# First attention pass of a four-layer graph network: sums of logits moved to TensorE, filler products, and 68 instead of 72 units of rows kept in the build

## What was changed

`spread_parts` now clears a range of PSUM with a product of zeros and adds the three bf16 parts of each tile into the same 8 columns with 12 products where there were 4. The node values are now a_dst - bound and 0.2 * a_dst - bound; the table of rows has 0.2 * a_src beside a_src, so 104 columns where there were 100. `add_sources` adds both source logits to the same PSUM columns with an f32 product by the identity. VectorE then takes the larger of the two sums with one reduce and caps it. Three small operations of VectorE per group are gone, and the order of its other work in the slot is another. TensorE makes three products of zeros with 256 columns in each slot (`keep_busy`). KEPT_BUILD is 68 where it was 72.

```diff
-T0 = D + H0
+T0 = D + 2 * H0
-KEPT_BUILD = LBODIES + 4
+KEPT_BUILD = LBODIES
...
-            project(0, w0, D + 2 * H0)
+            project(0, w0, D + 3 * H0)
...
+                mm(ps[:, 1 + q % 2, 0:GROUP * 2 * H0], zero_bf[:, :], zero_bf[:, 0:GROUP * 2 * H0], start=True, stop=False,
+                   skip_group_check=True)
                 for t in range(GROUP):
-                    m = mm(ps[:, 1 + q % 2, t * PARTS0:(t + 1) * PARTS0], onehot_t[:, t, :],
-                           qparts[0][:, bass.ds(w[t], PARTS0)], start=True, stop=True)
-                m.then_inc(spread[q], 1)
+                    for n in range(3):
+                        mm(ps[:, 1 + q % 2, t * 2 * H0:(t + 1) * 2 * H0], onehot_t[:, t, :],
+                           qparts[0][:, n * 2 * H0:][:, bass.ds(w[t], 2 * H0)], start=False, stop=False, skip_group_check=True)
+
+            def add_sources(q, j):
+
+                pe.wait_ge(fetched[q], j)
+                mm(ps[:, 1 + q % 2, 0:GROUP * 2 * H0].rearrange("p (j c) -> p j c", j=GROUP), ident[:, :],
+                   gath0[:, q * GROUP:(q + 1) * GROUP, D:T0], start=False, stop=True, skip_group_check=True).then_inc(spread[q], 1)
...
+            def keep_busy(n):
+
+                for _ in range(n):
+                    mm(ps[:, 4, 0:2 * P], zero_bf[:, :], iota2[:, :], start=True, stop=True)
+
             def slot0(q, i, last=False):
 
                 c, ic = (q + 2, i) if q < 2 else (q - 2, i + 1)
+                loaded = (i + 1) * 16 if last else pe.snap(i * 16 + 16)
                 if not (last and q >= 2):
                     turn(c, ic, ic)
+                if q < GROUPS - 1:
+                    add_sources(q + 1, loaded)
+                elif not last:
+                    add_sources(0, pe.snap(i * 16 + 32))
+                keep_busy(3)
                 pe.wait_ge(msgs[q], i + 1)
                 sums(q, i, D + H0 + 1, lambda t: msg[:, q, t, 0:D + H0 + 1])
                 if not (last and q >= 2):
...
+            chain(v.tensor_scalar(w0[:, D + H0:T0], w0[:, D:D + H0], SLOPE, None, ALU.mult))
...
-            chain(v.tensor_copy(guard, hv))
+            chain(v.scalar_tensor_tensor(out=guard, in0=a_dst, scalar=SLOPE, in1=hv, op0=ALU.mult, op1=ALU.subtract))
+            chain(v.tensor_tensor(a_dst, a_dst, hv, ALU.subtract))
...
-                    dve.wait_ge(fetched[q], g)
                     dve.wait_ge(spread[q], i + 1)
-                    parts = ps[:, 1 + q % 2, 0:GROUP * PARTS0].rearrange("p (j k c) -> p j c k", j=GROUP, k=3)
-                    dst = dvals[:, q % 2, :, :]
-                    v.tensor_reduce(dst, parts, AX, ALU.add).then_inc(link[q][0], 1)
+                    lg = logit[:, q % 2, :, 0:H0]
+                    v.tensor_reduce(lg, ps[:, 1 + q % 2, 0:GROUP * 2 * H0].rearrange("p (j k c) -> p j c k", j=GROUP, k=2), AX,
+                                    ALU.max).then_inc(link[q][0], 1)
+                    if old:
+                        add(p, 0, pi, w, width)
+                    dve.wait_ge(link[q][0], i + 1)
+                    v.tensor_scalar(lg, lg, WINDOW, None, ALU.min).then_inc(logits[q], 1)
                     if old:
                         make_onehots(p, pn + p * GROUP)
-                    dve.wait_ge(link[q][0], i + 1)
-                    lg = logit[:, q % 2, :, 0:H0]
-                    v.tensor_tensor(lg, gath0[:, q * GROUP:(q + 1) * GROUP, D:D + H0], dst[:, :, 0:H0], ALU.add).then_inc(link[q][1], 1)
-                    if old:
-                        add(p, 0, pi, w, width)
-                    dve.wait_ge(link[q][1], i + 1)
-                    v.scalar_tensor_tensor(out=lg, in0=lg, scalar=SLOPE, in1=lg, op0=ALU.mult, op1=ALU.max).then_inc(link[q][2], 1)
-                    if old:
-                        add(p, 1, pi, w, width)
-                    dve.wait_ge(link[q][2], i + 1)
-                    v.tensor_tensor(lg, lg, dst[:, :, H0:2 * H0], ALU.subtract).then_inc(link[q][3], 1)
-                    if old:
-                        add(p, 2, pi, w, width)
-
-                    dve.wait_ge(link[q][3], i + 1)
-                    v.tensor_scalar(lg, lg, WINDOW, None, ALU.min).then_inc(logits[q], 1)
-
-                    if old:
-                        add(p, 3, pi, w, width)
+                        for t in range(1, GROUP):
+                            add(p, t, pi, w, width)
                     messages(q, i, H0, C0, 0, gath0)
```

More of the change, by code:

```diff
@@ L155, in gnn_stack @@
         tab96 = tab[:, 0:NB * D].rearrange("p (w c) -> p w c", w=NB)
-        tab100 = tab[:, 0:NB * T0].rearrange("p (w c) -> p w c", w=NB)
+        tab104 = tab[:, 0:NB * T0].rearrange("p (w c) -> p w c", w=NB)
         tab192 = tab[:, :].rearrange("p (w c) -> p w c", w=NB)
@@ L182, in gnn_stack @@
         eps = sb("eps", [P, 1])
-        w0 = sb("w0", [D, D + 2 * H0])
+        w0 = sb("w0", [D, D + 3 * H0])
         w1 = sb("w1", [D + 1, D])
@@ L203, in gnn_stack @@
         msg = sb("msg", [P, GROUPS, GROUP, PITCH])
-        dvals = sb("dvals", [P, 2, GROUP, 2 * H0])
         logit = sb("logit", [P, 2, GROUP, H2])
@@ L433, in store_table @@
                     sp.dma_start(dram[:, c * PB:(c + 1) * PB, :], view[:, c * PB:(c + 1) * PB, :]).then_inc(s_table, 16)
-            store_table(0, tab100)
+            store_table(0, tab104)
             sp.wait_ge(s_ready, READY["sort"])
@@ L830, in _ @@
                 spread_parts(q, 0, q * GROUP)
+            add_sources(0, 16)
             with pe.Fori(0, ITERS - 1, 1) as i:
@@ L1235, in _ @@
             project(0, take0)
-            a_src, a_dst, guard = tab100[:, :, D:T0], there[:, :, 0:H0], there[:, :, H0:]
+            a_src, a_dst, guard = tab104[:, :, D:D + H0], there[:, :, 0:H0], there[:, :, H0:]
             chain(v.tensor_reduce(gmax[:, 0, :], a_src.rearrange("p w h -> p h w"), AX, ALU.max))
@@ L1277, in _ @@
             dve.wait_ge(s_wrap, 64)
-            htab = tab100[:, :, 0:D]
+            htab = tab104[:, :, 0:D]
             by_head = tmp[:, :, :].rearrange("p w (h c) -> p w h c", h=H0)
@@ L1297, in _ @@
                     dve.wait_ge(mx_gathered, (s + 1) * 16)
-                    v.tensor_copy(mx_wide_sb, bc(gath[:, 0, D:T0], P)).then_inc(mx_wide, 1)
+                    v.tensor_copy(mx_wide_sb, bc(gath[:, 0, D:D + H0], P)).then_inc(mx_wide, 1)
                     dve.wait_ge(mx_across, s + 1)
@@ L1554, in _ @@
             chain(v.memset(msg[:, :, :, D + H0:D + H0 + 1], 1.0))
+            for q in range(GROUPS):
+                for n in (1, 2):
+                    dve.sem_inc(link[q][n], ITERS)
             ready("listed")
@@ L1563, in body0 @@
             def body0(i, first):
-                g = (i + 1) * 16 if first else dve.snap((i + 1) * 16)
                 now = i * BODY if first else dve.snap(i * BODY)
```

## The computation

```python
h = (x @ W).reshape(n, HEADS, C_HEAD)
a_src = jnp.einsum('nhc,hc->nh', h, att_src)
a_dst = jnp.einsum('nhc,hc->nh', h, att_dst)
e = a_src[src] + a_dst[dst]
e = jnp.where(e > 0, e, NEG_SLOPE * e)          # NEG_SLOPE = 0.2
m = jax.ops.segment_max(e, dst, num_segments=n)
ex = jnp.exp(e - m[dst])
s = jax.ops.segment_sum(ex, dst, num_segments=n)
alpha = ex / (s[dst] + 1e-16)
msg = h[src] * alpha[:, :, None]
out = jax.ops.segment_sum(msg, dst, num_segments=n)
...
```

## The kernel as it stood

| | |
|---|---|
| time, median of 3 runs | 6468.08 us (6460.73 to 6468.43) |
| profiled execution, its own time | 6465.39 us |
| span of the profile | 6463.6 us |
| mean granted TensorE clock | 0.824 |
| busy: PE, PEld | 5063.9 us (78%), 4359.9 us (67%) |
| busy: DVE, ACT, POOL | 4585.0 us (71%), 2330.6 us (36%), 3259.0 us (50%) |
| first attention pass, its reduces | 1352.6 to 2464.0 us |

### One profiled run, no edit

How to read it: one execution, slowest core, us unless ns; L and a number is a source line. 1 busy time by engine, 2 the same in 40 slices (tenths; PEclk the granted TensorE clock), 3 DMA queues, 4 the chain that set the end, 5 groups by cost and what they waited for, 6 DMA issues and landing times.

```text
span 6463.6 us, 158718 instructions
## 1 busy us (share of the span) xinstructions
PE 5063.9 (78%) x44050; PEld 4359.9 (67%) x44051; DVE 4585.0 (71%) x13303; ACT 2330.6 (36%) x4186; POOL 3259.0 (50%) x3314
## 2 busy tenths in 40 slices
PE   2112888869999993999788888888888859998997
PEld 2111777758888882777677777777777747776775
DVE  6885999968888888665666666666666666655665
ACT  1001888845555563000444444444444430001000
POOL 5778777776667730000277777777777720000000
PEclk7555999955555555999899999999999969998998
DMA  4223888855555541888344444444444428885886
GB/s 87 68 71 77 291 291 289 291 155 150 148 149 150 148 121 51 268 267 261 103 118 118 117 117 117 117 117 117 117 118 117 118 66 268 267 261 174 267 268 202
DMA packets 758655, 1069.21 MB, mean 165 GB/s; under 512 B 346603, under 2 KB 488587, under 8 KB 758477
## 3 DMA queue, kind: packets, MB, share of 16 engines
q1 hardware_dynamic: 588210, 679.98, 35.1%
q0 software_dynamic: 131200, 245.76, 16.9%
q10 hardware_dynamic: 39168, 142.62, 5.4%
HBM read 831.94 MB, written 235.96 MB: 165 GB/s over the span
## 4 chain that ended last, share of the span: by engine, by line
POOL 39%; PE 27%; issue 16%; DVE 14%; DVEq 3%; ACT 1%; DMA 1%; SPq 0%; POOLq 0%; ACTq 0%
POOL gath L638 24%; POOL kept_rows L628 14%; PE ps L843 14%; PE ps L861 10%; DVE acc L1125 6%; DVEq L378 2%; PE ps L667 2%; DVE onehot L1104 1%; DVE logit L1584 1%; DVE logit L1588 1%; PE ps L656 1%; DVE dvals L1579 1%; DVE logit L1597 1%; DVE logit L1592 1%; POOL tab L615 0%
## 5 line engine op out<-in xcount | busy, mean ns | idle before, releaser
L628 POOL DMA_INDIRECT kept_rows<-table,src_s x1616 | 1642.6, 1016 | 582.9 <-issue 490.8
L638 POOL DMA_INDIRECT gath<-table,src_s x1616 | 1546.6, 957 | 548.7 <-issue 492.4
L714 PE MATMUL ps<-msg,onehot_f 128*128 128x101 f32 (+1 forms) x6464 | 1318.1, 368 | 128.8 <-DVE msg L1559 120.8
L714 PEld LDWEIGHTS ps<-msg,onehot_f 128*128 128x128 f32 x6464 | 1173.1, 272 | 250.5 <-DVE msg L1559 231.8
L843 PE MATMUL ps<-qp,tab 128*128 128x288 bf16 x6120 | 844.7, 287 | 141.9 <-DVEq L1096 141.5
L952 ACT ACTIVATE onehot_f<-onehot 128x512 f32<-128x512 bf16 x808 | 884.7, 1095 | 0.0
L1642 DVE TENSOR_REDUCE msg<-ps 128x96 f32<-128x288 f32 x1473 | 664.8, 451 | 307.3 <-issue 164.2
L1125 DVE TENSOR_TENSOR acc<-acc,ps 128x101 f32 (+1 forms) x3232 | 827.9, 256 | 57.6
L843 PEld LDWEIGHTS ps<-qp,tab 128*128 128x128 bf16 x6120 | 600.4, 98 | 296.5 <-issue 142.2
L1745 DVE TENSOR_TENSOR tab<-gath,ps 128x384 f32<-128x384 f32 x404 | 223.8, 554 | 787.8 <-DMA gath<-table,src_s 779.9
L956 ACT ACTIVATE msg<-logit 128x16 f32<-128x16 f32 (+1 forms) x808 | 179.8, 222 | 1616.9 <-DVE logit L1759 1131.7
(11 more groups left out here) (262 smaller groups left out, 6524.1 us busy)
## 6 DMA issues: line engine op xcount, KB each, us to landing
tab<-alist SPq DMA_DIRECT2D x612, 320.0 KB
alist<-tmp ACTq DMA_DIRECT2D x272, 512.0 KB
tab<-alist SPq DMA_DIRECT2D x528, 256.0 KB
fetch<-kept_rows SPq DMA_DIRECT2D x202, 400.0 KB
gath<-fetch SPq DMA_DIRECT2D x404, 200.0 KB
eattr<-in_edge_attr SPq DMA_DIRECT2D x1616, 48.0 KB
onehot_f<-alist SPq DMA_DIRECT2D x153, 288.0 KB, 3.2
onehot_f<-alist SPq DMA_DIRECT2D x132, 256.0 KB, 3.6
```

What stands on the lines that cost most here:

```text
L628: pool.indirect_dma_start(kept_rows[:, n % 2, t, :], None, table[0], bass.IndirectOffsetOnAxis(ap=src_s[:, s:s + 1], axis=0)).then_inc(gat ...
L638: pool.indirect_dma_start(gath[:, q * GROUP + j, 0:2 * D], None, table[1], bass.IndirectOffsetOnAxis(ap=src_s[:, s:s + 1], axis=0)).then_i ...
L714: m = mm(ps[:, 6 + q % 2, t * PITCH:t * PITCH + width], onehot_f[:, q, t, :], source(t), start=True, stop=True)
```

## On the chip

The kernel now needs 0.73% less time.

| | before | after |
|---|---|---|
| time, median | 6468.08 us | 6416.41 us (6416.23 to 6423.79, 3 runs) |
| ratio, 95% interval | | 0.9927 [0.9905, 0.995] |
| span of the profile | 6463.6 us | 6414.6 us |
| mean granted TensorE clock | 0.824 | 0.907 |
| reduces of the first pass, first and last start | 1352.6, 2464.0 us | 1329.2, 2432.9 us |

A forecast was written before the change was run, and what follows sets the result against it. The prediction took VectorE to bound the first attention pass before the change and TensorE after it, at 2.65 us a group. Its sum was 6468 - 40 (pass) - 28 (start) = 6400 us, 8 times in 10 between 6345 and 6540.

The forecast's parts named there:

- the earlier start of the pass: Before the first attention pass: four units of eight GpSimd gathers less, 40 us of wait, a third hidden, so 28 us.
- The chain of VectorE: First attention pass before the change: VectorE sets the pace, 2.75 us for each of 404 groups, busy 88% of the time.
- VectorE's slot: First attention pass after the change: VectorE needs about 2.05 us a group, so TensorE becomes the limit.
- the 0.55 forecast: First attention pass: three small operations and part of the reduce leave VectorE's slot, an estimated 0.55 us a group.
- the gain of the body: First attention pass: TensorE's 2.65 us a group makes 10.6 us a body against 11.0; 101 bodies give back 40 us.
- bounds for products with register addresses: TensorE's slot in the first attention pass: twelve such products take 0.68 to 1.30 us at the full clock.
- GpSimd isn't the new limit: First attention pass: GpSimd's 10 us a unit stays below 10.6 us a body.
- unbroken work should hold the upper level: First attention pass: TensorE's clock, 0.52 before, reaches 1.00 for a moment already, and unbroken work should hold it there.
- The risk that the prediction named for the lower level throughout: First attention pass: with TensorE's clock at the lower level throughout, the cost would be hundreds of microseconds.
- The prediction's unfavourable case: First attention pass: small products at 1.30 us, clock partly falling, 3.0 us a group, 6540 us; slower overall given 0.39.

## Looking back

### Why the prediction was right in the total, and where its terms were off

The forecast was 6400 us, the measurement 6416 against 6468 before. The main cause is the earlier start of the pass, worth 26 us when nothing else was changed; the work moved off VectorE shortened the pass by 7.7 us.

**The earlier start is half of the gain, and it was sized right.** The prediction took 28 us for four units of rows less before the pass. With this one constant changed in the kernel before, the time fell from 6465.55 to 6439.71 us, 26 us; with it put back in the changed kernel the time rose from 6416 to 6450 us, of which the first reduce's place explains 18. In the traces before and after, the wait from the end of the setup to the first reduce fell from 36.5 to 8.8 us, 27.7 us. It was a wait for GpSimd's gathers, for the most part with all other engines standing still.

**The chain of VectorE was the limit, and taking work from it moved the limit to TensorE.** The prediction had VectorE's slot at about 2.05 us after the change and TensorE's at 2.65. TensorE's measured 2.57 us within a body, and VectorE waited for it at 399 of 404 groups. That TensorE's lower clock wasn't the old limit was shown apart: the kernel before, with 68 units and six products of zeros added to each group, had TensorE at the full clock and no shorter a pass, 1113.5 against 1111.1 us, and in 1000 us of it TensorE's sums waited 242 times for VectorE's messages, 84 us. VectorE's slot after the change was never the limit in a run, so its 2.05 us stays an estimate; its busy time fell by 0.47 us a group, near the 0.55 forecast.

**The step that failed is the gain of the body.** It said 10.6 us a body against 11.0, so 40 us in 101 bodies. It set 2.65 us for each of four slots against an average before that had the border of two bodies in it (2.59 us within a body, 2.95 at its border). After the change TensorE's slot is 2.57 us within a body and 3.06 at the border, which makes (2432.9 - 1329.2) / 403 x 4 = 10.95 us a body by the first and last of VectorE's 404 reduces. The reduces span 7.7 us less than before, not 40. What took up the gain were twelve small products, which spread the node values to the edges and have their columns from registers. Each needs a register operation on TensorE's queue, about 0.12 us after the one before, and at the upper clock the sums of 0.88 us ahead of them hide only a part. With constant columns in place of columns from registers the twelve took 0.30 us where they took 0.92, and the kernel 6354.69 us. At that speed the next limit was GpSimd's gathers, 10.3 us a body. The prediction's bounds for products with register addresses, 0.68 to 1.30 us for twelve, held the value, and its statement that GpSimd isn't the new limit was right.

**The clock held, but not for the reason given.** The prediction said that unbroken work should hold the upper level. Without the three fillers (products with weights of zero and 256 columns, made in each group to keep TensorE at work) it was shown busy 118.84 us of 120, and the clock stood at 0.50; with one filler of 256 columns a slot it was 0.58, with three 1.00. The kernel without them took 6538.74 us, 122 us more than the changed one, and 73 us more than the kernel before. So the fillers decide whether the change is a gain or a loss. The risk that the prediction named for the lower level throughout, "hundreds of microseconds", was too large: there a group without fillers took 2.96 us, and the small products only 0.32 us of it, because the sums ahead, 1.8 us at that clock, hid their register operations. The prediction's unfavourable case, 3.0 us a group and 6540 us, meets the 6538.74 us of this kernel by chance: it had put the small products at 1.30 us and the fall of the clock in a part of the pass only.

**The sum came close in part by chance.** The forecast had 40 us for the pass, where 7.7 came. In the traces the first reduce stands 23.4 us earlier (27.7 us less of wait, after a setup that ended 4.3 us later), and with the 7.7 us of the pass that is 31 us of the 49 between the spans. The other 18 lie behind the pass, in stages that the change doesn't touch, and made good a part of the miss. The third layer's pass took 2025.4 us instead of 2032.2, and was 2025 to 2029 us in all five profiles with the new first pass and 2032 in the three with the old one; why wasn't tried and stays open. The norm and projection after it took 80.0 us to the next stage instead of 90.4, with the clock at 1.00 in the one profile and at 0.50 in the other:

```profile
5269.40:5277.40 8.00, 7.96 (x38) 7.43 (x38) 5.38 (x16) 1.91 (x5) 0.00 (x0) 0.50 0.00 0
5277.40:5285.40 8.00, 7.92 (x36) 7.01 (x35) 5.04 (x13) 3.47 (x6) 0.00 (x0) 0.50 0.00 0
```

```profile
5230.90:5238.90 8.00, 7.02 (x55) 5.91 (x54) 7.00 (x23) 4.04 (x9) 0.00 (x0) 1.00 0.00 0
5238.90:5246.90 8.00, 7.18 (x56) 6.35 (x56) 6.45 (x22) 3.89 (x8) 0.00 (x0) 1.00 0.00 0
```

These are stretches of that projection before (first fence) and after (second), for the same 98 products with the weights of this layer, which started over 31.9 us before and 21.8 us after. Over the eight profiles the time from the end of the third layer's pass to the last additions of the kernel was 1177 to 1194 us without a pattern, so a difference of some 10 us there is no gain of the change. From the two single steps, 26 us for the constant and 15 us for the rest, one would expect 6425 us; the interval of the ratio, 0.9905 to 0.995, has 6436 us as its upper end and so allows it.

### What to carry to other kernels

When work moves from a full engine to another, count the instructions that it becomes there and how each gets its address: at the upper clock twelve products of 8 columns cost 0.92 us with register addresses and 0.30 us with constant ones, and this ate what three operations on VectorE had given back. Behind long products the register operations were hidden; to order the work so on purpose wasn't tried. Look for the stretch where all engines wait for one; here a constant that decides how far a gather must be ahead was worth 26 us, and all the rest of the change 15. Where TensorE stays at the lower clock although it is shown busy, a few wide products can raise it, but try their number (one wasn't enough here), and leave them out when the engine isn't the limit: there six of them brought nothing, 6438.17 against 6439.71 us. And count a loop's border in the slot: it was 0.5 us of TensorE in each body.

### What the runs showed of the hardware

- **A busy TensorE can stay at the lower clock.** 247.30 us busy of 250 in products, 243.89 in weight loads, and a granted clock of 0.50 (1.2 GHz) through the pass; with three products of zeros by 256 columns in each slot it was 1.00 (2.4 GHz). The Trainium skill, "TensorE: Matmul & The Clock Gate", section "What's actually happening", says that the gate is set by how busy TensorE has been recently. This trace doesn't agree if busy is read as the profile's busy time; which share of what is counted the runs don't tell.
- **Small products were faster at the lower clock than at the upper.** Twelve with register addresses took 0.32 us by their starts at 0.50 and 0.92 us at 1.00. Their register operations come about 0.12 us apart at both levels (twelve start over 1802.3 to 1803.7 us at 0.50 and over 1901.8 to 1903.1 us at 1.00), and are hidden where the sums ahead are long enough: at 0.50 the last one stands where the products begin (1803.7 us). Twelve with constant columns took 0.30 us at the upper clock, 25 ns each.
- The Trainium skill, "TensorE: Matmul & The Clock Gate", section "Wait — 56ns, not 53.3ns?", gives about 25 ns as the least distance of two products however narrow they are. The 25 ns with constant columns agree; for the register operations' 0.12 us no figure of that section stands.
- **The same projection ran at either level** in different profiles, 80.0 or 90.4 us with the norm ahead of it, so a difference of 10 us between two traces need not come from the change.
